# An eight-core attention and expert kernel: own rows side by side, the second norm's scale applied early

## The chip, the cores and the metric

The kernel runs on all 8 cores of one Trainium2 chip. Each core is given one of the two sequences and one quarter of its 1,024 query rows, and no core talks to another. The metric is the device time in microseconds of the slowest core. A core has five engines with a queue each: PE (TensorE), DVE (VectorE), ACT (ScalarE), POOL (GpSimd) and SP (SyncE, here for transfers only). Each works through its own list strictly in order and waits on semaphores that the others raise.

## The reference, cut to what matters

```python
x = L0_attn_summaries                                  # (2, 1024, 128)
x = x + attn(layernorm(x), Wq, bq, Wk, bk, Wv, bv, Wo, bo)   # causal, only the 8 largest scores of a row count
x = x + ffn(layernorm(x), ...)

def ffn(x):
    h = rms(x, n1_w)
    q, k, v = rms(heads(h @ wq.T), qn_w), rms(heads(h @ wk.T), kn_w), heads(h @ wv.T)   # 16 heads of 8
    ao = softmax(causal(q @ k.T * 8 ** -0.5)) @ v @ wo.T      # first 32 columns set to 0
    x = x + ao
    xf = rms(x, n2_w)
    wts = top-2 of 4 experts from softmax(xf @ gate_w.T)
    moe = sum over 4 experts of wts[:, e] * expert_e(xf)      # first 32 columns set to 0
    return x + moe
```

## The kernel before, in words

The 1,024 rows are 8 tiles of 128. A core needs the first attention for all of them, since the second attention reads keys and values of every row. Of each tile it owns 32 rows, every fourth one, so 256 in all, and only for these does it compute queries of the second attention and the experts. A group is two tiles; there are four.

What each engine does, and in which order, is one long string of words, `SCHEDULE`. Each engine walks through it and picks the words that are its own. A word such as `av.3@4` is a step, its number and the PSUM bank. A bank's next user waits until the last one was read. `SIDE` names for some steps the engine that does each number of it (`a` ACT, `v` DVE, `p` POOL).

The steps that matter here, with their lines:

- First attention, for tile n: `scores` (L1148, on PE), `top` and `choose` (L814 and L820: the 8 largest, and where they are, DVE), `exp` (L699 to L701, ACT), `select` (L828 on DVE or L650 on POOL: keeps the 8), `turn` (L1066: transposes), `takeT` (L708), `av` (L1161), `rden` and `x1` (L832, L838: divide by the sum and add the residual). The sum of the exponentials comes out of `select` on DVE, and out of a small extra exponential of the 8 values (L699) for the tiles that POOL selects.
- Second norm and projections, for group g: `stats` and `z` (L842, L850, L855: mean and variance), `zc` (L490: subtract the mean), `zT` (L1066 transposes of both tiles, L1173 and L1175 below), `takez` (L716, L717), `kq` and `v` (L1183, L1190: keys, queries, values). The rows are not divided by their deviation. For keys and queries the head norm that follows removes the scale anyway, if its small constant is scaled along (`epsu`, L616, L717, L871). Values get it as a scale when they are taken out (`takeV`, L748).
- Own rows are picked by matmuls with a 0/1 matrix `sel2`: their transposes (L1173), the matching constants (L1175), and the rows themselves (`own`, L1230, taken by ACT at L764).
- Head norm, for group g: `rms` (L864 to L880, DVE), `seed` (ACT), `kn`, `hi`, `r1`, `mid`, `lo`, `more`, `moreh`: keys and queries are split in three bf16 parts each. `keyT` and `qT` (L1199) transpose them, `takeK` (L526) and `takeQ` (L536) copy them to `kst` and `qst`.
- Row maxima of the second attention: 22 units `m` (L1221, L1223, PE), each reduced by `mr` (L904, DVE). When a group and half of the heads are done, `most` (POOL) writes the maxima beside the queries, `qT2` (L1207) transposes again, `takeQ2` (L546) copies. Below, the stretch of the units is called the m stretch.
- Second attention: 30 steps `s2` (L1244, L1249), `e2` (L760, ACT), `v2` (L1259), then `sums`, `back`, `inverse`, `heads`.
- Experts, for each half of the own rows: `proj`, `x2`, `gate`, `hb` (L1292), `down` (L1302), `out` (L1057).
- `idle` (L1110): matmuls on zeros whose result nobody reads.

The weights come in two transfers on SP's queue, behind the constants `cst` and behind a wait for the first attention's weights.

## Time and profile before

| | before |
|---|---|
| median of the runs | 110.14 us (2 runs, 110.13 to 110.15) |
| profiled execution, its own time | 110.15 us |
| its span on the slowest core (core 3) | 108.3 us |
| spans of the other cores | 106.7 to 107.1 us, core 5 108.3 us (its clock 0.984, as core 3's) |
| last weights on SP's queue | issued at 6.2 us, landed 9.6 us later |
| PE busy | 99.2 us (92%) |
| DVE busy | 84.5 us (78%) |
| ACT busy | 75.2 us (69%) |
| POOL busy | 34.3 us (32%) |

The profile is of the slowest core. Busy times are the union over an engine's instructions. A PE instruction's end is modelled, so the distance from the start of one run of matmuls to the start of the next tells more than the sum of durations. An f32 matmul shows as two records. The span starts with the first instruction; 1.85 us of the execution's own time lie outside it.

### The profile page before, as it was taken

To read this page: it belongs to the slowest core of one execution; us is meant where nothing else is said; L and a number is where in the kernel's file an instruction comes from. 1 tells how busy PE (TensorE), PEld (TensorE's weight loads), DVE (VectorE), ACT (ScalarE), POOL (GpSimd) and SP (SyncE) were. 2 spreads that over 40 slices of the span, in tenths; PEclk is the share of its full clock that TensorE was granted. 3 is DMA by queue.
4 is the path that set the end of the run, shared out by engine and by line. 5 is a ranking of instruction groups with operands and counts; after the bars stand their busy time and mean duration, and the time that the engine had idled before them with its cause. 6 is when DMAs were issued, how large, how long until landed. Compare 5 with 4: busy or idle time off the path is not lost.

```text
span 108.3 us, 3135 instructions; the slowest of 8 cores (106.7 to 108.3 us)
## 1 busy us (share of the span) xinstructions
PE 99.2 (92%) x1182; PEld 76.4 (70%) x1182; DVE 84.5 (78%) x268; ACT 75.2 (69%) x175; POOL 34.3 (32%) x97
## 2 busy tenths in 40 slices
...
GB/s 70 224 181 223 327 142 0 0 0 0 3 6 0 0 0 0 6 0 3 0 6 0 0 0 0 6 0 0 0 6 0 6 9 0 0 6 0 24 3 24
DMA packets 1855, 3.46 MB, mean 32 GB/s; under 512 B 176, under 2 KB 1456, under 8 KB 1840
## 3 DMA queue, kind: packets, MB, share of 16 engines
...
## 4 chain that ended last, share of the span: by engine, by line
PE 59%; DVE 18%; ACT 11%; issue 8%; POOL 2%; POOLq 0%
DVE mx L904 10%; PE ps L1292 8%; PE ps L1259 8%; PE ps L1148 7%; PE ps L1066 6%; PE ps L1244 4%; PE ps L1161 4%; PE ps L1302 3%; PE ps L1221 3%; PE ps L1199 2%; ACT kst L526 2%; PE ps L1132 2%; DVE qst L794 2%; PE ps L1138 2%; ACT qst L536 2%
## 5 line engine op out<-in xcount | busy, mean ns | idle before, releaser
L904 DVE TENSOR_REDUCE mx<-ps 128x1 f32<-128x768 f32 (+3 forms) x22 | 23.8, 1117 | 2.1 <-PE ps L1223 2.0
L760 ACT ACTIVATE pt<-ps 128x512 f32<-128x512 f32 (+3 forms) x30 | 19.2, 685 | 4.7 <-PE ps L1249 2.7
L1221 PE MATMUL ps<-kst,qst 128*128 128x512 bf16 (+1 forms) x48 | 13.1, 346 | 1.3 <-ACT pt L760 0.7
L1259 PE MATMUL ps<-pt,vg 128*32 128x128 f32 (+3 forms) x240 | 12.1, 308 | 0.4 <-ACT pt L760 0.4
L1244 PE MATMUL ps<-qst,kst 64*128 64x64 bf16 (+3 forms) x240 | 8.3, 196 | 2.2 <-ACT qst L546 1.3
L1244 PEld LDWEIGHTS ps<-qst,kst 64*128 64x128 bf16 x240 | 5.4, 94 | 7.0 <-issue 2.3
L627 POOL CAST pad<-mx 128x8 bf16<-128x8 f32 x8 | 2.1, 266 | 23.5 <-DVE mx L904 23.5
L1161 PE MATMUL ps<-vo,pselT 128*128 128x128 f32 x72 | 9.1, 276 | 0.0
L1148 PE MATMUL ps<-xT,qT 128*128 128x512 f32 (+3 forms) x24 | 9.0, 498 | 0.0
L650 POOL TENSOR_TENSOR psel<-prob,repl 128x512 f32<-128x512 f32 (+3 forms) x4 | 7.0, 1746 | 5.2 <-ACT prob L701 5.2
L1161 PEld LDWEIGHTS ps<-vo,pselT 128*128 128x128 f32 x72 | 8.5, 192 | 0.0
L1223 PE MATMUL ps<-cst,identb 128*128 128x256 bf16 x32 | 8.4, 273 | 0.0
L1221 PEld LDWEIGHTS ps<-kst,qst 128*128 128x128 bf16 x48 | 3.8, 97 | 5.4 <-DVE mx L904 1.8
L1259 PEld LDWEIGHTS ps<-pt,vg 128*32 128x32 f32 x240 | 5.5, 108 | 2.9 <-issue 0.6
L1110 PE MATMUL ps<-idle 128*128 128x128 bf16 x60 | 5.7, 266 | 1.8 <-DVE idle L791 1.0
L1199 PEld LDWEIGHTS ps<-identb,pad 128*128 128x128 bf16 x96 | 6.6, 110 | 1.1 <-issue 1.0
L1199 PE MATMUL ps<-identb,pad 128*128 128x128 bf16 x96 | 7.2, 242 | 0.1
L786 ACT ACTIVATE hid<-ps 128x128 f32<-128x128 f32 x22 | 5.6, 277 | 2.1 <-PE ps L1292 2.0
L546 ACT COPY qst<-ps 64x256 bf16<-64x256 bf16 x12 | 4.4, 365 | 3.6 <-PE ps L1207 3.5
L708 ACT COPY pselT<-ps 128x128 f32<-128x128 f32 (+7 forms) x8 | 5.1, 639 | 2.5 <-PE ps L1066 2.4
L1110 PEld LDWEIGHTS ps<-idle 128*128 128x128 bf16 x60 | 5.0, 123 | 2.3 <-DVE idle L791 1.0
L526 ACT COPY kst<-ps 128x1024 bf16<-128x1024 bf16 x5 | 4.9, 1026 | 2.2 <-PE ps L1199 2.2
...
## 6 DMA issues: line engine op xcount, KB each, us to landing
...
```

Source lines behind the costliest of these rows:

```text
L526: copy(kst[:, :, t * P:(t + 1) * P], bank_of("keyT", t).bitcast(BF16).rearrange("p (n k) -> p n k", n=PAIRS)).then_inc(side_signal("takeK" ...
L760: nc.scalar.activation(pt[:, n % NPT, :, :, 0:wdt], two("s2", n, 2 * CH).rearrange("p (a n q) -> p a n q", a=2, n=4)[:, :, :, 0:wdt], ACT. ...
L904: v.tensor_reduce(mx[:, g, p:p + np_], two("m", n, np_ * keys).rearrange("p (n k) -> p n k", n=np_), AX_X, ALU.max, negate=True).then_inc( ...
L1110: mm(bank_of(what, n)[:, 0:P], idle[:], idle[:], start=True, stop=True)
L1148: last = mm(bank[:, 0:wdt], qT[:, n * P:(n + 1) * P], xT[:, k0:k0 + wdt], start=True, stop=not diag)
L1161: last = mm(bank_of(what, n)[:, 0:D], pselT[:, n % 2, kb * P:(kb + 1) * P], vo[:, kb, :], start=(kb == 0), stop=(kb == n))
L1199: last = nc.tensor.transpose(bb[:, p * P:(p + 1) * P], pad[:, g, AT[i] + 2 * SLOT * p:AT[i] + 2 * SLOT * (p + 1)], identb[:])
L1221: last = mm(both[:, at:at + wdt], ql, kst[:, p + i, k0:k0 + wdt], start=True, stop=not diag)
L1223: last = mm(both[:, at + wdt - 2 * P:at + wdt], identb[:], mask_q, start=False, stop=True)
L1244: last = mm(banks[:, a, i, 0:half], kst[rr, p, kb * P:(kb + 1) * P], ql, start=(i == 0), stop=not diag, skip_group_check=True)
L1259: last = mm(bank[32 * i:32 * i + 32, :, at:at + half], vg[:, kb, 4 * quad + i, :], pt[:, n % NPT, :, i, 0:half], start=first, stop=final)
L1292: last = mm(bank_of(what, n)[:, 0:P], wt, rr, start=(q == 0), stop=(q == nr - 1))
```

## The change

Rows leave the first attention in another order. `turn` multiplies by a permutation instead of the identity: in even tiles the other 96 rows come first and the 32 own rows last, in odd tiles the own rows first. In a pair of transposed tiles the 64 own rows then lie side by side, so `takez` reads them with one overlapping pattern, and the selection matmuls L1173, L1175 and L1230 are gone. The permutations and the rows of x in that order come in a new transfer `xq` (1,280 values per partition, 640 KB), on SP's queue ahead of the weights; `cst` shrinks from 224 to 160 KB. The own rows reach `xo` by 8 small transfers on SP's queue.

`zc` now multiplies by the inverse deviation as well, which POOL works out first (`zroot`, two instructions, with a wait of DVE and POOL on it). In exchange `epsu` and its instructions, the second `z` step and the scale of the values are gone. The sum of the exponentials comes out of `av` as a 129th column of `vo`, so L699 and the accumulators of `select` are gone, and `rden` waits for `av`.

`takeK` is on ACT for all 8 tiles (before 5), `takeQ` on DVE for all 4 groups (before 2) with contiguous 64-element runs. `SCHEDULE` is new from end to end.

```diff
-        "takeK": "aaaavvav",
-        "takeQ": "vaav",
+        "takeK": "aaaaaaaa",
+        "takeQ": "vvvv",
...
-idle.0@0 lower.0 pads.0 pads.1 values.0 pads.2 pads.3 ln.0 ln.1 agg.0 root.0 idle.1@0 ln.2 ln.3 agg.1 xn.0 idle.2@0 root.1 xn.1 fold.0@0 xn.2 xT.0@1
+idle.0@0 pads.0 pads.1 root.0 ln.0 ln.1 agg.0 ln.2 ln.3 agg.1 xn.0 idle.1@0 root.1 xn.1 fold.0@4 xn.2 xT.0@6 pads.2 takefold.0 fold.1@1 takeX.0 xn.3
...
-            eng.wait_ge(z_step, Z * g + 1)
+            eng.wait_ge(zroot_ready, g + 1)
             for t in (2 * g, 2 * g + 1):
-                ins = eng.tensor_scalar(tmp[:, t, :], xs[:, t, :], mv[:, t, 0:1], None, ALU.subtract)
+                ins = eng.tensor_scalar(tmp[:, t, :], xs[:, t, :], mv[:, t, 0:1], zr[:, 1, t:t + 1], ALU.subtract, ALU.mult)
...
             sp.wait_ge(wb_in, 16)
+            sp.dma_start(xq[:].rearrange("p t d -> p (t d)"), xp).then_inc(xq_in, 16)
+            sp.dma_start(w[:, W_ATT:W_ALL], wts).then_inc(wf_in, 16)
             sp.dma_start(cst[:], place).then_inc(place_in, 16)
-            sp.dma_start(w[:, W_ATT:W_ALL], wts).then_inc(wf_in, 16)
             sp.dma_start(w2[:], wts2.rearrange("(r p) n -> p r n", p=P)).then_inc(wf_in, 16)
+
+            for t in range(NT):
+                i = t % SHARE
+                sp.wait_ge(x1_ready, t + 1)
+                at = 0 if t % 2 else P - R
+                sp.dma_start(xo[R * i:R * i + R, t // SHARE, :], xs[at:at + R, t, :]).then_inc(own_ready, 16)
...
+                elif what == "zroot":
+
+                    bt = slice(2 * n, 2 * n + 2)
+                    pool.wait_ge(z_step, n + 1)
+                    if n == 0:
+                        pool.wait_ge(half_ready, 1)
+                    pool.tensor_scalar(zr[:, 0, bt], mv[:, bt, 1], 1.0 + RMS_EPS, RMS_EPS * LN_EPS, ALU.mult, ALU.add).then_inc(zroot_step, 1)
+                    pool.wait_ge(zroot_step, n + 1)
+                    pool.tensor_tensor(zr[:, 1, bt], zr[:, 0, bt], half[:, 0:2], ALU.pow).then_inc(zroot_ready, 1)
...
-                        nc.scalar.activation(e8[:, n, :], m8[:, n, :], ACT.Exp, bias=negm[:, n:n + 1], scale=float(D) ** -0.5, accum_out=den[:, n:n + 1])
...
-                    wait_sides(dve, "select", n)
-                    v.reciprocal(rden[:, n:n + 1], den[:, n:n + 1]).then_inc(rden_ready, 1)
+                    dve.wait_ge(av_done, n + 1)
+                    v.reciprocal(rden[:, n:n + 1], bank_of("av", n)[:, D:D + 1]).then_inc(rden_ready, 1)
...
-                        last = turn(two(what, n, P * (n + 1))[:, kb * P:(kb + 1) * P], psel[:, n % 2, kb * P:(kb + 1) * P])
+                        last = nc.tensor.transpose(two(what, n, P * (n + 1))[:, kb * P:(kb + 1) * P], psel[:, n % 2, kb * P:(kb + 1) * P], xq[:, n % 2, :])
...
                     for h in range(2):
-                        turn(bank[:, h * P:(h + 1) * P], tmp[:, 2 * g + h, :])
-                    for h in range(2):
-
-                        mm(bank[:, 2 * P + h * 2 * R:2 * P + (h + 1) * 2 * R], tmp[:, 2 * g + h, :], C("sel2"), start=True, stop=True)
-                    for h in range(2):
-                        last = mm(bank[:, 3 * P:3 * P + 1], sel4(h), val[:, g, 3 * H + h:3 * H + h + 1], start=(h == 0), stop=(h == 1))
+                        last = turn(bank[:, h * P:(h + 1) * P], tmp[:, 2 * g + h, :])
...
-                elif what == "own":
-
-                    pe.wait_ge(x1_ready, 4 * n + 4)
-                    pe.wait_ge(place_in, 16)
-                    for i in range(4):
-                        last = mm(bank_of(what, n)[R * i:R * i + R, 0:D], C("sel2")[:, 0:R], xs[:, 4 * n + i, :], start=True, stop=True)
-                    last.then_inc(own_done, 1)
```

On PE, this is the place where the first attention's last scores stand, in the kernel before: tiles 5 to 7 of `turn` and `scores`, with the first group's `zT` right behind the last scores (`ps<-ident,psel` is a `turn`, `ps<-xT,qT` are scores, `ps<-vo,pselT` is an `av`, `ps<-ident,tmp` the two transposes of a `zT`).

```order
L1066 MATMUL ps<-ident,psel 128x128 x3
L1148 MATMUL ps<-xT,qT 128x512
L1148 MATMUL ps<-xT,qT 128x384
L1150 MATMUL ps<-maskb,identb 128x128
L1066 MATMUL ps<-ident,psel 128x128 x4
L1161 MATMUL ps<-vo,pselT 128x128 x3
L1148 MATMUL ps<-xT,qT 128x512 x2
L1150 MATMUL ps<-maskb,identb 128x128
L1066 MATMUL ps<-ident,tmp 128x128 x2
L1173 MATMUL ps<-cst,tmp 128x64 x2
L1175 MATMUL ps<-val,cst 128x1 x2
L1161 MATMUL ps<-vo,pselT 128x128 x4
```

The same place on PE in the changed kernel (`ps<-xq,psel` is now a `turn`, `ps<-w,zTs` the first `kq`).

```order
L1112 MATMUL ps<-idle 128x128 x6
L1150 MATMUL ps<-xT,qT 128x512 x2
L1152 MATMUL ps<-maskb,identb 128x128
L1165 MATMUL ps<-vo,pselT 128x129 x3
L1158 MATMUL ps<-xq,psel 128x128 x5
L1165 MATMUL ps<-vo,pselT 128x129 x12
L1158 MATMUL ps<-xq,psel 128x128 x13
L1068 MATMUL ps<-ident,tmp 128x128 x2
L1165 MATMUL ps<-vo,pselT 128x129 x6
L1180 MATMUL ps<-w,zTs 128x128 x3
```

All scores now stand ahead of every `av`, and the first group's `zT` has moved from right behind the last scores to behind `av.0` to `av.4` (3 and 12 blocks) and `turn.4` to `turn.6` (5 and 13 blocks).

On DVE, this is the m stretch of the kernel before from the sixth unit on (`mx<-ps` is an `mr`, `kst<-ps` a `takeK`, `qst<-ps 64x8x2x32` a `takeQ`, `qst<-ps 64x4x2x32` a `takeQ2`, `kq<-kq,pad` an `r1`).

```order
L546 COPY qst<-ps 64x4x2x32 x2
L904 TENSOR_REDUCE mx<-ps 128x2
L526 COPY kst<-ps 128x8x128 x2
L509 TENSOR_TENSOR kq<-kq,pad 128x384
L521 COPY pad<-pad 128x3x16x8 x2
L893 COPY pad<-pad 128x2x16x8
L894 COPY pad<-pad 128x16x8
L904 TENSOR_REDUCE mx<-ps 128x1 x3
L536 COPY qst<-ps 64x8x2x32 x2
L526 COPY kst<-ps 128x8x128
L926 COPY avs<-ps 128x256
L904 TENSOR_REDUCE mx<-ps 128x1 x6
```

The same stretch of DVE's list in the changed kernel (`qst<-ps 64x8x64` is now a `takeQ`).

```order
L906 TENSOR_REDUCE mx<-ps 128x4
L906 TENSOR_REDUCE mx<-ps 128x2 x2
L521 COPY pad<-pad 128x3x16x8 x2
L509 TENSOR_TENSOR kq<-kq,pad 128x384
L540 COPY qst<-ps 64x8x64 x2
L550 COPY qst<-ps 64x4x2x32 x2
L895 COPY pad<-pad 128x2x16x8
L896 COPY pad<-pad 128x16x8
L906 TENSOR_REDUCE mx<-ps 128x1 x3
L540 COPY qst<-ps 64x8x64 x2
L906 TENSOR_REDUCE mx<-ps 128x1 x5
L928 COPY avs<-ps 128x256
```

The three key copies have left DVE's m stretch, and the copies `takeQ.2` and `takeQ.3` stand there where before there was one.

## Rows read from the trace of the kernel before

**Rows 1.** Spans and granted TensorE clock of two cores.
```profile
core 0: 106.8 us, clock 1.000
...
core 3: 108.3 us, clock 0.984
```

**Rows 2.** Chain of work that ended last, share of the span by engine.
```profile
PE 59%; DVE 18%; ACT 11%; issue 8%; POOL 2%; POOLq 0%
```

**Rows 3.** Stretches: length, PE, PEld, DVE, ACT, POOL busy (instructions), clock, DMA.
```profile
0.00:9.00 9.00, 7.20 (x75) 6.57 (x75) 6.54 (x25) 2.97 (x8) 6.61 (x44) 1.00 0.66 162
...
20.00:30.00 10.00, 10.00 (x74) 8.17 (x73) 9.61 (x26) 8.97 (x19) 4.34 (x8) 1.00 0.00 1
...
83.00:106.30 23.30, 23.00 (x398) 19.91 (x394) 13.40 (x80) 17.20 (x53) 1.11 (x2) 1.00 0.02 6
```

**Rows 4.** The stretch 53 to 59 us in short windows, core 3.
```profile
53.00:56.00 3.00, 1.69 (x32) 0.94 (x33) 2.96 (x10) 2.13 (x5) 2.02 (x5) 0.97 0.00 0
56.00:59.00 3.00, 3.00 (x31) 2.37 (x24) 2.20 (x3) 1.32 (x3) 1.15 (x4) 0.50 0.03 5
```

**Rows 5.** The whole m stretch up to 74 us on undisturbed core 1, one window.
```profile
45.00:74.00 29.00, 24.45 (x316) 15.20 (x314) 26.22 (x47) 20.12 (x44) 7.78 (x20) 1.00 0.00 1
```

**Rows 6.** PE's instructions in time: start us, us, engine, line, operation, tiles, count.
```profile
16.59 1.25 PE L1148 MATMUL ps<-xT,qT 128*128 128x512 f32 x4
...
24.32 0.56 PE L1173 MATMUL ps<-cst,tmp 128*128 128x64 f32 x4
...
25.13 1.14 PE L1161 MATMUL ps<-vo,pselT 128*128 128x128 f32 x8
...
27.31 0.83 PE L1183 MATMUL ps<-w,zTs 128*128 128x128 f32 x6
...
33.55 1.04 PE L1066 MATMUL ps<-ident,psel 128*128 128x128 f32 x8
34.43 3.51 PE L1161 MATMUL ps<-vo,pselT 128*128 128x128 f32 x30
37.78 0.38 PE L1066 MATMUL ps<-ident,tmp 128*128 128x128 f32 x2
...
45.39 0.28 PE L1221 MATMUL ps<-kst,qst 128*128 128x256 bf16 x1
...
77.41 0.40 PE L1244 MATMUL ps<-qst,kst 64*128 64x128 bf16 x8
77.74 0.40 PE L1207 MATMUL ps<-identb,pad 128*128 128x128 bf16 x4
```

**Rows 7.** DVE's instructions in time.
```profile
17.93 0.83 DVE L814 MAX8 m<-ps 128x8 f32<-128x640 f32 x1
...
26.70 1.22 DVE L820 MATCH_REPLACE8 repl<-m,ps 128x1024 f32<-128x1024 f32 x1
...
32.12 1.03 DVE L871 SCALAR_TENSOR_TENSOR val<-val,epsu 128x48 f32<-128x48 f32 x1
...
48.94 1.22 DVE L904 TENSOR_REDUCE mx<-ps 128x2 f32<-128x1024 f32 x1
...
80.72 1.22 DVE L904 TENSOR_REDUCE mx<-ps 128x1 f32<-128x1024 f32 x1 [0.84 <-PE ps L1223]
```

**Rows 8.** POOL's instructions in time.
```profile
5.35 0.72 POOL L571 TENSOR_TENSOR sm<-sm,half 128x2 f32<-128x2 f32 x1
...
30.73 2.37 POOL L650 TENSOR_TENSOR psel<-prob,repl 128x1024 f32<-128x1024 f32 x1 [0.67 <-ACT prob L701]
```

**Rows 9.** Groups of instructions by line: count, then busy us, mean ns of one.
```profile
L526 ACT COPY kst<-ps 128x1024 bf16<-128x1024 bf16 x5 | 4.9, 1026 | 2.2 <-PE ps L1199 2.2
...
L526 DVE COPY kst<-ps 128x1024 bf16<-128x1024 bf16 x3 | 2.1, 692 | 0.8 <-PE ps L1199 0.8
...
L536 DVE COPY qst<-ps 64x512 bf16<-64x512 bf16 x4 | 1.7, 419 | 0.1
```

**Rows 10.** L871 on DVE: count, duration ns min/median/max, first and last start.
```profile
L871 DVE SCALAR_TENSOR_TENSOR val<-val,epsu x4: 198/205/1033, 32.1 to 51.7; 128x48 f32<-128x48 f32 x4
```

More of the change, by code:

```diff
@@ L145 @@
 MOST = 2
-Z = 2
+Z = 1
 Y = 3
@@ L173 @@
-z.5 rden.7 seed.0 turn.7@4 takekq.1 rms.2 rms.3 eps.2 av.6@0 rms.4 takeT.7 rms.5 kn.1 kn.0 takeV.0 av.7@1 rms.6 hi.0 x1.6 seed.1 stats.6 r1.0 moreh.0
-rms.7 rms.8 mid.0 zT.2@0 rms.9 x1.7 takez.2 stats.7 z.6 lo.0 own.0@1 own.1@2 zc.3 hi.1 v.1@3 z.7 more.0 takeO.0 kq.2@0 eps.3 takeO.1 r1.1 takeV.1 y.0
-keyT.0@1 mid.1 moreh.1 keyT.1@2 takekq.2 lo.1 y.1 more.1 zT.3@3 takeK.0 root.3 rms.10 keyT.2@0 rms.11 takeK.1 keyT.3@1 y.2 qT.0@4 takeK.2 takeQ.0
-qT.1@2 most.0 v.2@5 takeQ.1 m.0@6 takez.3 mr.0 takeK.3 kq.3@0 v.3@2 seed.2 m.1@3 takekq.3 rms.12 kn.2 rms.13 qT2.0@1 rms.14 mr.1 m.2@6 takeV.2
```

187 lines of the change are left out of this document (92 added, 95 removed).

## The prediction

> **What bounds the kernel now.** I read the spans of the cores first, then the chain that ended last, then the busy times by stretch, and last each engine's instructions in time.
>
> The spans show that the profiled core is no ordinary one. Core 3 took 108.3 us and so did core 5; the other six took about 106.8, as core 0 did [rows 1]. On core 3 the granted clock fell to 0.50, the lower level of 1.2 GHz, between 56 and 59 us, right after three microseconds in which PE was busy for 1.69 only [rows 4]. That cost 108.3 - 106.8 = 1.5 us, and since the time is that of the slowest core, these 1.5 us are in the 110.15.
>
> The chain is PE's for 59% and DVE's for 18% [rows 2]. By stretch there are three parts. From 20 to 30 us PE is full and DVE almost (9.61 of 10) [rows 3]: the first attention. From the first unit of the m stretch (45.39) [rows 6] to its last reduction (80.72 + 1.22 = 81.9) [rows 7] DVE sets the pace: on core 1, which kept its clock, it was busy for 26.22 of 29.00 us, and PE for 24.45, so PE idled 4.55 us there [rows 5]. From 83 us on PE is full again, 23.00 of 23.30 [rows 3]. So a saving on PE counts ahead of 45 us and behind the m stretch, and a saving on DVE counts inside it, until PE is full.
>
> **The change, part by part.**
>
> *PE work that goes.* L1173 and L1175 take from 24.32 to 25.13, 0.81 us for one group [rows 6], 3.2 us for four. The eight matmuls of the own rows (L1230) are a quarter as wide in their weights; I put them at 0.07 us each against the 0.81 / 4 = 0.2 of one of those, 0.6 us. Together 3.8 us. The 129th column makes each `av` block less than 1% longer; one block of 128 columns takes (37.78 - 34.43) / 15 = 0.22 us, so 36 of them gain under 0.1 us. A transposed block is 0.88 / 8 = 0.11 us before [rows 6] and still one block through a permutation, which costs the same. This 3.8 us isn't the sum; it bounds it later on.
>
> *Start.* The memset of the values' columns, some 1 us on DVE, leaves the head of its list. The first rows of x had landed by then, but the second block is awaited from DRAM, so at most half a microsecond comes of it. I take 0.4; the stretch 0 to 9 shows PE idle for 1.8 us there anyway [rows 3].
>
> *First attention.* In the new order all small scores and the values' projections precede `scores.4`. From `q.1` on these are 0.5 (q.1) + 2.6 (scores 0 to 3) + 0.4 (transposes) + 0.9 + 1.1 + 0.9 (vo, q, vo) + 0.1 = 6.5 us of PE work, from about 8.4 us to 14.9. So `scores.4`, 1.3 us long, ends near 16.2; before it began at 16.59 and ended near 17.9 [rows 6]. From there DVE needs the eight operations `top` and `choose` of tiles 4 to 7. Before they took from 17.93 to 26.70 + 1.22 = 27.9 us [rows 7], 10.0 us, with about 1.8 us of other tiles' `x1`, `stats` and `zc` between them. In the new list only one `rden` and `x1` stand between, 0.4 us. So the last `choose` ends at 16.2 + 10.0 - 1.8 + 0.4 = 24.8 instead of 27.9. PE follows: from the end of `scores.7`, near 22.5, it has `av.0` to `av.4` (15 blocks, 3.3 us) and `turn.4` to `turn.6` (18 blocks, 2.0) ahead of `zT.0`. The first group's `kq` then starts near 29.4, 2.1 us **later** than now (27.31) [rows 6]; but the last `av`, behind 21 more blocks of `av`, 8 of `turn`, two `kq` and one `v`, ends near 36.8 instead of 37.8.
>
> *The seam.* `zroot` is new. Its tensor_tensor is the operation of L571, 0.72 us [rows 8], its tensor_scalar some 0.2; with two handovers I take 1.1 us a group. For groups 0 and 1 other DVE work (`select.6`, several `x1`) covers it; for group 3 nothing does, but its rows are due late. In return DVE loses a step of `z`, ACT loses `epsu` and four small exponentials (L699), and `takez` shrinks from 384 to 320 columns. Group 0 needs about 9 us from `kq` to its first unit by the sum of its steps (copies 0.9, `rms` with its seed 2.1, `kn` 0.9, three splits 2.5, transposes 0.9, two `takeK` at 1.0) plus queueing; with ACT's `takeT.7` and a second `takekq` in front of `hi.0` I get the first unit at 42.3 instead of 45.4. It doesn't hold. The second unit needs group 1, whose head norm waits on POOL for `kn` and `lo` and then for four key copies in one row on ACT, at 1.03 us each [rows 9]. I reach 47.3 for it, so the second `mr` starts at 48.0 against 48.94 now [rows 7]. DVE's queue can't pass it. **Taken: -0.9 us; bounds: -3.1 (all of the first unit's lead) and +2.1 (group 0's delay passed on).**
>
> *DVE in the m stretch, from the second `mr` on.* Three key copies leave: 3 x 0.69 = -2.1 us. `takeQ` stands there twice instead of once; a pair took 2 x 0.42 = 0.84 [rows 9], the new contiguous form perhaps 0.65, so +0.45 (bounds: +0.8 at the old price, 0 if the two take what one took). Part of group 2's and 3's `rms` and one `r1` are done ahead of the second `mr`, -1.1; one `inverse` with `heads` moves in, +0.35. Sum -2.4. All 22 reductions stay, 1.1 us each on average. The price is on ACT, where three more `takeK` (3.1 us) and two `takeQ` fewer (-2.3) stand; `keyT.4` to `keyT.7` then wait for ACT, between exponentials. I allow 0.9 us more DVE idle for it. The last reduction ends 0.9 + 2.4 - 0.9 = 2.4 us earlier.
>
> *Behind it.* Ahead of the last unit the new list has four more `s2` steps, 0.33 us each by the distance 77.41 to 77.74 [rows 6], 1.3 us, and one `v2`, `back` and `aoT`, about as much again. Half of these 2.4 us I count, 1.2, since PE is already full in the last units.
>
> *Transfers.* `xq` adds 640 KB ahead of the weights. DMA moved 162 GB/s on average over the first 9 us [rows 3], so 640 KB are 4 us more, and the weights, landed at 6.2 + 9.6 = 15.8 us before, land near 20; they are first used by `kq.0` at 29. `xq` itself is due at the first `turn`, near 15 us, and should land near 11. The 8 own-row transfers have over 5 us until `y.0`. All at nothing; if `xq` came late, every microsecond past 15 would be paid in full.
>
> **Sum: -0.9 - 2.4 + 0.9 - 1.2 = -3.6 us**, from 110.15 to 106.5 (the runs' median is 110.14, so nothing is to be corrected). Against PE's bound: it says that of 3.8 us of removed work nearly all is gained, with PE's idle time about unchanged, which is what a list with the same two bounds should do. The clock's 1.5 us stay in.
>
> **A rule weighed.** At 32.12 us L871 took 1.03 us on DVE and ended with POOL's L650 (30.73 + 2.37 = 33.10) [rows 7, 8]; the median of its kind is 0.2 [rows 10]. In the new list DVE's `select.6` (1.1 us) and `zc.0` run when POOL has `select.7`. By this row the later one stands until the other is through, 0.8 us there, and up to the 2.37 us of a whole L650 if they start together. The Trainium skill, "SBUF — State Buffer", section "Who interferes with whom", has the same: a DVE instruction with two SBUF inputs, or one in a two-port mode, and a GpSimd instruction share a port pair as an exclusive lock, and the loser blocks for the whole instruction. By that rule one such meeting would make the sum 106.5 plus what is left of `select.7`; the trace agrees at 32.12 us.
>
> **Rivals.**
>
> 1. *The clock doesn't fall this time* (or falls where it costs nothing). For it: core 0 and five more kept it [rows 1]. Against: the m stretch keeps its pockets, and between 38 and 47 us I count only 5.8 us of PE work in 9.4. Time: 106.5 - 1.5 = 105.0. If the seam also delivers more of its 3.1 us: down to 103.
>
> 2. *POOL and DVE block each other at the seam.* `select.7` lasts 2.37 us [rows 8]; if it, or the DVE operation that meets it, stands for the whole of it, everything behind moves by up to 2.4 us: 106.5 + 2.4 = 108.9. A second fall of the clock gives 108.0, and so does a seam at zero with 0.6 us more idle. All near or within 2%.
>
> 3. *The other side: POOL becomes the bound at the seam.* Its list there is `select.7` 2.4, four `zroot` of 1.1, `zc.2` 1.2, `kn.1` 1.4. If each `zroot` stands uncovered in the chain of its group, 4 x 1.1 = 4.4 us are added, and PE, which waits, gains nothing from lost work: 110.15 + 4.4 = 114.5. It decides once the first unit starts later than 45.4 + 2.2 = 47.6. Against: POOL was busy 4.34 of 10 us from 20 to 30 [rows 3], and I find the covers named above.
>
> 4. *Nothing moves*: the removed work lay where PE had slack, and the m stretch starts when it did. Against it speaks DVE's own -2.4.
>
> **How the numbers follow.** My own sum, 106.5: 0.42. Rival 1, 103 to 105.2: 0.24. Rival 2, 4 and mixtures, 107.5 to 110.2: 0.26. Rival 3, above 112.3: 0.08. Two per cent of 110.14 is 2.2 us, about what a measurement of this kernel tells from no change. Faster by more (under 107.9): 0.42 + 0.24 and a small part of rival 2, 0.70. Within: 0.22. Slower: 0.08. The range 103.2 to 110.2 leaves out rival 3 and the ends of rivals 1 and 2, together less than 0.2; its ends are the seam's bounds, with and without the clock's 1.5.
>
> **What would show it.** Start: `scores.4` ends near 16.2 and the last `choose` near 24.8. Seam: `kq.0` near 29.4, the last `av` done by 36.8, the first unit at 42.3, the second `mr` at 48.0. m stretch: its last reduction near 79.5 on a core with the dip, 78 without; `takeQ` pairs of 0.65. Removed work: PE's busy time about 95.5. It would be wrong if `turn` through `xq` took more than 0.11 a block, if DVE waited on a `zr` tile for more than a microsecond, if PE waited for `xq`, or if ACT's `takeK` made DVE idle for over 2 us more than now.

## The result, and the profile after

The changed kernel takes 111.52 us (median of 27 runs, 110.22 to 112.81) where the kernel before took 110.12 on the same chips. The ratio is 1.010, 95% interval 1.007 to 1.013: no gain, a small loss, where the prediction had 106.5. The profiled execution took 110.48 us, and its parts below are set against it. In some executions one die, or both, shows a lower clock and takes some per cent longer; the ratios leave such runs out, the medians don't.

The spans of two cores, the ones to put beside [rows 1]:

```profile
core 2: 105.7 us, clock 0.996
core 3: 108.7 us, clock 0.984
```

Core 2 is now the exception: the other seven lie between 107.4 and 108.7 us, and all of those show a fall of the clock. Before, two of eight did. The chain that ended last, beside [rows 2]:

```profile
PE 53%; DVE 14%; issue 11%; POOL 10%; ACT 7%; DMA 3%; DVEq 0%; POOLq 0%
```

GpSimd went from 2% of the chain to 10%. That is the first hint, since GpSimd is busy for only 35% of the span. The same stretches of core 3 as in [rows 3], then two that hold the seam between the two attentions:

```profile
0.00:9.00 9.00, 7.37 (x61) 6.67 (x62) 5.72 (x24) 3.21 (x8) 5.18 (x32) 1.00 0.69 156
20.00:30.00 10.00, 8.82 (x63) 6.99 (x63) 9.03 (x22) 7.80 (x11) 6.23 (x8) 1.00 0.02 4
83.00:106.30 23.30, 23.25 (x399) 20.22 (x399) 14.69 (x82) 17.44 (x53) 2.45 (x6) 1.00 0.02 6
...
28.00:35.00 7.00, 4.64 (x34) 4.22 (x33) 5.20 (x14) 3.09 (x4) 4.55 (x5) 0.89 0.05 13
35.00:40.00 5.00, 5.00 (x39) 5.00 (x38) 3.01 (x16) 2.70 (x7) 2.48 (x4) 0.82 0.03 7
```

PE, which was full from 20 to 30 us, is busy for 8.82 of 10 there and for 4.64 of 7 from 28 to 35, and its clock falls right after, to 0.82 on average over the next five. What it waited for is in its instructions in time (core 3, beside [rows 6]):

```profile
32.22 0.41 PE L1068 MATMUL ps<-ident,tmp 128*128 128x128 f32 x2 [2.32 <-DVE tmp L490]
...
34.20 1.49 PE L1180 MATMUL ps<-w,zTs 128*128 128x128 f32 x6
...
40.14 1.98 PE L1165 MATMUL ps<-vo,pselT 128*128 128x129 f32 x16
...
47.57 0.27 PE L1218 MATMUL ps<-kst,qst 128*128 128x256 bf16 x1
```

A wait of 2.32 us for `zc.0` (L490), and then `kq.0` (L1180), which takes 1.49 us instead of 0.83. DVE, beside [rows 7]:

```profile
15.82 1.57 DVE L842 SCALAR_TENSOR_TENSOR psel<-repl,prob 128x384 f32<-128x384 f32 x1 [0.35 <-DVE repl L834]
...
25.19 1.22 DVE L834 MATCH_REPLACE8 repl<-m,ps 128x1024 f32<-128x1024 f32 x1
...
27.51 1.07 DVE L842 SCALAR_TENSOR_TENSOR psel<-repl,prob 128x896 f32<-128x896 f32 x1
...
29.45 2.62 DVE L490 TENSOR_SCALAR tmp<-xs,mv,zr 128x128 f32<-128x128 f32 x2 [0.54 <-POOL zr L633]
...
53.56 2.36 DVE L906 TENSOR_REDUCE mx<-ps 128x2 f32<-128x1024 f32 x2
...
83.83 1.23 DVE L906 TENSOR_REDUCE mx<-ps 128x1 f32<-128x1024 f32 x1 [0.89 <-PE ps L1220]
```

And POOL, beside [rows 8]:

```profile
14.40 2.58 POOL L658 TENSOR_TENSOR xq<-xq,bvo 128x512 f32<-128x512 f32 x2
...
27.62 1.01 POOL L631 TENSOR_SCALAR zr<-mv 128x2 f32<-128x2 f32 x1 [2.59 <-DVE mv L861]
28.71 0.71 POOL L633 TENSOR_TENSOR zr<-zr,half 128x2 f32<-128x2 f32 x1
29.39 2.34 POOL L667 TENSOR_TENSOR psel<-prob,repl 128x1024 f32<-128x1024 f32 x1
```

Laid side by side these two lists show three meetings. `select.2` (DVE, 15.82) took 1.57 us; with nothing beside it, it takes 0.56 (e3 below). It lies against the second half of POOL's bias additions, which end at 16.98. `zroot.0` (POOL, 27.62) took 1.01 us for 2 columns, and 0.19 to 0.21 for every other group; it ended at 28.63, `select.6` on DVE at 28.58. And `zc.0` (DVE, 29.45) took 2.62 us, and 0.57 for group 1; it ended at 32.07, and `select.7` on POOL at 31.73. In each the instruction that came second ended shortly behind the first, by 0.41, 0.05 and 0.34 us, and its own duration in the profile holds the wait. All eight cores show 2.62 us for `zc.0`. At the first meeting two cores show the other order. On cores 2 and 6 the selection starts ahead of the second bias addition; it takes 0.73 and 0.76 us there, and POOL's two additions take 2.88 and 2.87 instead of 2.58. DVE's and POOL's rows on core 2:

```profile
15.21 0.73 DVE L842 SCALAR_TENSOR_TENSOR psel<-repl,prob 128x384 f32<-128x384 f32 x1
...
14.20 2.88 POOL L658 TENSOR_TENSOR xq<-xq,bvo 128x512 f32<-128x512 f32 x2
```

Three groups of instructions, beside [rows 9]:

```profile
L526 ACT COPY kst<-ps 128x1024 bf16<-128x1024 bf16 x8 | 7.8, 1021 | 2.4 <-PE ps L1196 2.4
...
L490 DVE TENSOR_SCALAR tmp<-xs,mv,zr 128x128 f32<-128x128 f32 x6 | 4.1, 726 | 0.5 <-POOL zr L633 0.5
...
L540 DVE COPY qst<-ps 64x512 bf16<-64x512 bf16 x8 | 3.3, 418 | 0.1
```

The m stretch is compared from the start of the second reduction to the start of the last, since a window by the clock ([rows 5]) holds other work in the two kernels. Core 1 of the kernel before:

```profile
48.97:79.15 30.18, 26.05 (x350) 14.76 (x349) 28.31 (x46) 20.13 (x39) 7.78 (x20) 1.00 0.01 2
```

Core 2 of the changed kernel:

```profile
50.58:80.86 30.28, 27.82 (x405) 16.59 (x406) 27.12 (x46) 22.23 (x40) 7.03 (x26) 1.00 0.01 2
```

### The profile page after: what moved, and what is told of

The parts are those of the page before. It is cut to its first block, busy times and chain, and to the rows that moved or that the text cites. A ratio compares the mean times of both kernels' runs of the same rounds, so it can differ in the third digit from the quotient of the medians.

```text
span 108.7 us, 3032 instructions; the slowest of 8 cores (105.7 to 108.7 us)
## 1 busy us (share of the span) xinstructions
PE 95.4 (88%) x1134; PEld 73.9 (68%) x1134; DVE 86.7 (80%) x262; ACT 73.0 (67%) x160; POOL 37.6 (35%) x101
## 4 chain that ended last, share of the span: by engine, by line
PE 53%; DVE 14%; issue 11%; POOL 10%; ACT 7%; DMA 3%; DVEq 0%; POOLq 0%
PE ps L1249 9%; PE ps L1282 7%; PE ps L1218 6%; PE ps L1234 6%; PE ps L1165 5%; DMA xs<-in_x 3%; PE ps L1196 3%; PE ps L1180 3%; PE ps L1068 2%; POOL xq L658 2%; DVE mx L906 2%; PE ps L1220 2%; PE ps L1150 2%; PE ps L1292 2%; PE ps L1158 1%
## 5 line engine op out<-in xcount | busy, mean ns | idle before, releaser
L906 DVE TENSOR_REDUCE mx<-ps 128x1 f32<-128x768 f32 (+3 forms) x22 | 23.9, 1123 | 3.0 <-PE ps L1220 2.7
L1249 PE MATMUL ps<-pt,vg 128*32 128x128 f32 (+3 forms) x240 | 11.1, 300 | 0.0
L1165 PE MATMUL ps<-vo,pselT 128*128 128x129 f32 x72 | 10.3, 298 | 0.0
L1165 PEld LDWEIGHTS ps<-vo,pselT 128*128 128x128 f32 x72 | 9.6, 211 | 0.5 <-issue 0.3
L526 ACT COPY kst<-ps 128x1024 bf16<-128x1024 bf16 x8 | 7.8, 1021 | 2.4 <-PE ps L1196 2.4
L644 POOL CAST pad<-mx 128x8 bf16<-128x8 f32 x8 | 1.9, 234 | 20.6 <-DVE mx L906 20.6
L1196 PE MATMUL ps<-identb,pad 128*128 128x128 bf16 x96 | 6.6, 219 | 1.3 <-DVE pad L896 1.3
L1112 PE MATMUL ps<-idle 128*128 128x128 bf16 x60 | 6.3, 277 | 1.2 <-DVE idle L803 1.0
L1196 PEld LDWEIGHTS ps<-identb,pad 128*128 128x128 bf16 x96 | 5.5, 98 | 2.5 <-DVE mx L906 1.5
L717 ACT ACTIVATE prob<-ps,negm 128x128 f32<-128x128 f32 (+7 forms) x8 | 5.9, 733 | 1.4 <-DVE repl L834 0.8
L1112 PEld LDWEIGHTS ps<-idle 128*128 128x128 bf16 x60 | 5.5, 127 | 1.7 <-DVE idle L803 1.0
L1158 PE MATMUL ps<-xq,psel 128*128 128x128 f32 x36 | 5.4, 277 | 1.2 <-ACT prob L717 1.1
```

Of the source, the lines that this page charges most:

```text
L526: copy(kst[:, :, t * P:(t + 1) * P], bank_of("keyT", t).bitcast(BF16).rearrange("p (n k) -> p n k", n=PAIRS)).then_inc(side_signal("takeK" ...
L906: v.tensor_reduce(mx[:, g, p:p + np_], two("m", n, np_ * keys).rearrange("p (n k) -> p n k", n=np_), AX_X, ALU.max, negate=True).then_inc( ...
L1112: mm(bank_of(what, n)[:, 0:P], idle[:], idle[:], start=True, stop=True)
L1165: last = mm(bank_of(what, n)[:, 0:D + 1], pselT[:, n % 2, kb * P:(kb + 1) * P], vo[:, kb, :], start=(kb == 0), stop=(kb == n))
L1196: last = nc.tensor.transpose(bb[:, p * P:(p + 1) * P], pad[:, g, AT[i] + 2 * SLOT * p:AT[i] + 2 * SLOT * (p + 1)], identb[:])
L1249: last = mm(bank[32 * i:32 * i + 32, :, at:at + half], vg[:, kb, 4 * quad + i, :], pt[:, n % NPT, :, i, 0:half], start=first, stop=final)
```

## Experiments

The theory was: the meetings of POOL and DVE at the seam, above all `select.7` with `zc.0`, hold group 0 up, and PE's wait behind it costs the clock on top. Rivals: the new chain over `zroot` costs the time, whatever else lies there; ScalarE's three more key copies do; the clock alone does.

Every kernel ran beside the kernel before. "Lag" is the time from the start of the last MATCH_REPLACE8 to the start of the first reduction of the m stretch, read from each core's instructions in time; it leaves out what happened earlier. Of `SCHEDULE` the diffs show only the words around an edit.

| kernel | last MATCH_REPLACE8 starts, 8 cores | lag | median us | ratio to before, 95% |
|---|---|---|---|---|
| before | 26.7 to 27.1 | 19.8 | 110.12 | 1 |
| after | 23.8 to 25.2 | 23.8 to 24.0 (seven cores), 22.4 (core 2) | 111.52 | 1.010 (1.007 to 1.013) |
| e1 select.7 on DVE | 23.8 to 24.9 | 21.5 | 107.96 | 0.977 (0.972 to 0.983) |
| e2 idle matmuls at the seam | 23.6 to 26.2 | 22.4 | 110.15 | 0.989 (0.980 to 0.999) |
| e3 bias later | 23.9 to 25.8 | 23.9 to 24.0 (six), 22.4 (two) | 109.68 | 0.995 (0.991 to 0.999) |
| e4 e1 without zroot | 23.6 to 25.2 | 20.6 | 108.28 | 0.981 (0.976 to 0.987) |
| e5 old sides | 23.8 to 25.1 | 22.4 to 24.0 | 114.19 | 1.032 (1.025 to 1.039) |
| e6 before, new sides | 26.7 to 27.1 | 19.8 | 109.66 | 0.996 (0.992 to 1.000) |
| e7 select.7 waits for zc.0 | 23.7 to 25.2 | 20.8 to 21.1 | 107.41 | 0.980 (0.974 to 0.986) |
| e8 zc.0 first | 23.6 to 25.6 | 22.1 | 108.31 | 0.983 (0.977 to 0.989) |
| e9 e7, e3, longer warming | 23.8 to 25.4 | 20.8 to 20.9 | 106.96 | 0.972 (0.968 to 0.976) |
| e10 longer warming | 23.6 to 25.6 | 22.4 to 24.0 | 110.66 | 1.005 (1.001 to 1.009) |
| e11 before, idle matmuls | 26.7 to 27.2 | 19.8 | 109.62 | 0.994 (0.991 to 0.997) |
| e12 e7, e3, values first, 36 idle | 24.5 | 20.8 to 20.9 | 106.81 | 0.975 (0.969 to 0.980) |

### e1: select.7 on DVE

```diff
-        "select": "vvvpppvp"}
+        "select": "vvvpppvv"}
```

> The changed kernel (110.5 us in its profiled execution, 1.010 times before) with the last selection, 128x1024, on VectorE instead of GpSimd. Theory (at the seam between the two attentions GpSimd's selection, 2.34 us, holds up VectorE's zc.0, 2.62 us instead of 0.57; TensorE then waits 2.3 us and its clock falls): zc.0 takes about 0.57 us, TensorE's wait ahead of zT.0 is under 0.7 us, the clock between 28 and 40 us stays at 1.00 on most cores, kq.0 starts at about 31.5 us (34.2), and the time falls by 2.1 us of wait plus 0.5 to 1.5 us of clock, less the 1.2 us that VectorE now pays for the selection: 107.5 us, 106.5 to 109. Rival A (the zroot chain itself, z to zc over GpSimd, 2 us, is what costs): zc.0 is short, but the time stays above 109.5. Rival B (the loss is made later, where ScalarE copies the keys): 110 to 110.5, kq.0 earlier but the second reduction still at 53 us.

DVE of core 3:

```profile
28.42 0.60 DVE L490 TENSOR_SCALAR tmp<-xs,mv,zr 128x128 f32<-128x128 f32 x2 [0.54 <-POOL zr L633]
28.94 1.22 DVE L842 SCALAR_TENSOR_TENSOR psel<-repl,prob 128x1024 f32<-128x1024 f32 x1
```

`zc.0` takes 0.60 us, PE's wait ahead of `zT.0` is 0.31 us, every core has a clock of 0.999 or 1.000, and the time fell by 3.3% against the changed kernel, with DVE doing 1.2 us more. The zroot chain was untouched, so rival A falls, and so does rival B. But the edit also removed an exponential of 1.15 us from ScalarE and made the selection 1.1 us shorter. e7 takes these away.

### e7: select.7 waits for zc.0

```diff
+                    if n == 7:
+                        wait_sides(pool, "zc", 0)
                     pool.tensor_tensor(psel[:, n % 2, 0:wdt], prob[:, n % 2, 0:wdt], repl[:, n % 2, 0:wdt], ALU.subtract).then_inc(side_signal("select", n), 1)
```

> The changed kernel with one wait more: GpSimd's select.7 waits until VectorE's zc.0 is done; it stays on GpSimd, with its two exponentials on ScalarE. Theory (the two hold each other up when they overlap): zc.0 takes 0.57 us instead of 2.62, TensorE's wait ahead of zT.0 falls from 2.3 us to about 0.3, kq.0 starts 2 us earlier (7.6 to 7.8 us behind the last MATCH_REPLACE8 instead of 9.1), the clock stays up, select.7 ends 0.65 us later than before; the time falls by 1 to 2.5 us, to 108 to 109.5, though select.7 may hold up another operation with two inputs of VectorE behind it. Rival (zc.0 was slow for another reason, as its own new form with two factors): zc.0 stays above 2 us and the time at 110.5 or more.

POOL and DVE of core 3 (its line numbers are two higher):

```profile
30.07 2.35 POOL L669 TENSOR_TENSOR psel<-prob,repl 128x1024 f32<-128x1024 f32 x1 [0.81 <-DVE tmp L490]
```

```profile
29.30 0.60 DVE L490 TENSOR_SCALAR tmp<-xs,mv,zr 128x128 f32<-128x128 f32 x2 [0.54 <-POOL zr L633]
29.82 0.60 DVE L855 SCALAR_TENSOR_TENSOR xs<-ps,rden,xq 128x128 f32<-128x128 f32 x2
30.34 0.48 DVE L859 BATCH_NORM_STATS2 st<-xs 128x6 f32<-128x128 f32 x2
```

No work was moved or taken away, a wait was **added**, and the time fell from 1.010 to 0.980 of before. So it is the overlap itself that cost the time. The expectation was 108 to 109.5; it was better, as `select.7` then held up nothing: the two `x1` (L855), one input in PSUM and one in SBUF, and BATCH_NORM_STATS2 ran at full speed beside it. The Trainium skill has this in "SBUF — State Buffer", section "Who interferes with whom": what contends with GpSimd is a VectorE instruction with two SBUF inputs or one in a two-port mode, which `tensor_scalar` can enter, and one with at most one SBUF input outside those modes does not. The rows agree on both sides: `zc.0`, a tensor_scalar within SBUF, 2.62 against 0.60 us; L855, 0.60 us for two with or without `select.7`.

### e2: idle matmuls in the wait

```diff
-IDLE = [(30, None, 0), (8, "ln_step", 2), (8, "agg_done", 2), (6, "xn_ready", 1), (4, "xT_done", 1), (4, "q_done", 1)]
+IDLE = [(30, None, 0), (8, "ln_step", 2), (8, "agg_done", 2), (6, "xn_ready", 1), (4, "xT_done", 1), (4, "q_done", 1), (40, None, 0)]
-zT.0@5
+idle.6@5 zT.0@5
```

> The changed kernel with 40 idle matmuls between turn.6 and zT.0, where TensorE waits 2.32 us: its data still comes at 32.1 us, but TensorE doesn't stand still. If the fall of the clock after that wait (0.84 in 30:35, 0.69 in 35:38) is a cost of its own, the clock stays at 1.00 until 40 us, kq.0 starts at 32.5 us instead of 34.2, and the time is 1.5 us lower: 109.0. Rival (the clock is slack there, VectorE and GpSimd set the pace): 110.0 to 110.6 although the clock stays up; if the clock falls all the same, 110.5.

The first of the two stretches of core 3 shown above (length, PE, PEld, DVE, ACT, POOL busy, clock, DMA), in this kernel:

```profile
28.00:35.00 7.00, 6.98 (x82) 6.74 (x81) 6.08 (x20) 2.53 (x6) 4.09 (x6) 1.00 0.05 13
```

The clock is 1.00 on all eight cores, `kq.0` takes 0.83 us, and `zc.0` still 2.63. The lag is 22.4 to 22.5 us on all cores instead of 23.8 to 24.0 on seven: **the fall of the clock cost 1.6 us**, and core 2 of the changed kernel, which had the same 2.32 us of waiting but kept its clock, says the same with its 22.4. So the wait was followed by the fall on seven cores of eight. The time moved by 1.4 us (110.15), not to the 109.0 expected, and the interval is wide; in the profiled run the slowest core is core 2 with 108.1 us, which was late from its start (see e10).

### e3: the second bias addition later

```diff
-select.2 bias.1 turn.1@4
+select.2 turn.1@4
-x1.0 negm.7 takeT.3
+x1.0 negm.7 bias.1 takeT.3
```

> The changed kernel with GpSimd's second bias addition (1.27 us) moved from ahead of the first selections to behind negm.7, where GpSimd is idle. Theory (it holds up VectorE's selection of 128x384, 1.57 us instead of 0.53): that selection takes 0.5 to 0.6 us, scores.4's maximum starts at 16.4 us instead of 17.3, the last MATCH_REPLACE ends 0.9 us earlier at 25.5, and the time is 0.9 us lower, 109.6. Rival (the maxima wait for TensorE's scores or for select.7's chain, not for VectorE): the last MATCH_REPLACE ends at 26.2 to 26.4 and the time stays at 110.3 to 110.6.

DVE of core 3, `select.2` and the last MATCH_REPLACE8:

```profile
15.69 0.56 DVE L842 SCALAR_TENSOR_TENSOR psel<-repl,prob 128x384 f32<-128x384 f32 x1 [0.35 <-DVE repl L834]
...
24.24 1.21 DVE L834 MATCH_REPLACE8 repl<-m,ps 128x1024 f32<-128x1024 f32 x1
```

`select.2` is back at 0.56 us, the last MATCH_REPLACE8 starts at 23.9 to 24.4 us on all cores but one (core 4, see e10) instead of 24.5 to 25.2 on six of eight, and the time is 109.68: 0.9 us was right for the profiled runs (110.48 to 109.60), and the rival is out. By the medians it is 1.8 us, as only 2 of the 12 runs belong to the higher group that the changed kernel has in 15 of 27 (see e10); why, no run shows. The two bias additions are old work; that they met `select.2` came from the new order.

### e4: e1 without the root of each group

```diff
+            pool.memset(zr[:, 1], 1.0).then_inc(zroot_ready, 1)
-            eng.wait_ge(zroot_ready, g + 1)
+            eng.wait_ge(z_step, g + 1)
+            eng.wait_ge(zroot_ready, 1)
-                elif what == "zroot":
...
```

> The kernel of e1 (select.7 on VectorE) without the root of each group: the factor is 1 from the start, zc waits for the means alone and GpSimd's two operations a group are left out, so the normed rows are only centred, not scaled. It prices the new chain z, GpSimd twice, zc. Theory (it is on the path at group 0: 0.16 us, 1.01 us, 0.71 us and the way back, with VectorE idle 0.54 us): zc.0 follows select.6 and x1.2 at once, choose.7 to kq.0 is 7.1 to 7.3 us instead of 7.8, and the time is 0.5 to 0.7 us below e1: 107.3. Rival (the zroot chain costs its whole 1.9 us, as z.0 ends 2.0 us ahead of zc.0): 106.1. Rival (VectorE's order alone sets it): as e1, 107.9.

From the start of the last MATCH_REPLACE8 to `kq.0` it is 7.1 us instead of 7.8, and the spans are 103.7 to 105.3 instead of 104.7 to 105.9: the chain over POOL costs 0.6 us up to `kq.0` and 1.0 by the lag (20.6 against 21.5); the theory had 0.5 to 0.7. This kernel leaves the scaling by the deviation out, so its normed rows are only centred. The medians (108.28 against 107.96) don't show it; four of the six runs lie over a microsecond above the profiled one. That zroot is a term of its own rests on the traces, not on the ratio.

### e5 and e6: the sides of the copies

e5 puts the old sides into the changed kernel, e6 the new ones into the kernel before:

```diff
-        "takeK": "aaaaaaaa",
-        "takeQ": "vvvv",
+        "takeK": "aaaavvav",
+        "takeQ": "vaav",
```

> The changed kernel with the copies of the keys and queries put back where before has them (three of eight key copies and two of four query pairs the other way round between ScalarE and VectorE), in the changed order. Rival B (ScalarE's three more key copies hold up the first maxima: m.1 waits 1.47 us on kst): the waits on kst go, the second reduction starts 1 us earlier than 53.6, time 109.3 or less. Theory (the loss is at the seam, ahead of them): the time is as it was or higher, 110.3 to 112, as VectorE gets 2.1 us of work back in the stretch in which it has the most.

> The kernel before with only the new sides of the copies: all eight key copies on ScalarE, all four query pairs on VectorE, everything else as before. The prediction's sum had 2.1 us less and 0.45 us more of VectorE's work, and 0.9 us of it given back as idle time: 0.75 us lower, 109.4. If what the old sides cost in the new order (3.2 to 3.6 us) is a property of the sides alone, this kernel is 3 us faster than before: 107. If ScalarE's copies in before's order come late for the maxima (takeV still has its scale on ScalarE there), 110 to 112.

Second and last reduction of e5, core 2:

```profile
51.68 2.35 DVE L906 TENSOR_REDUCE mx<-ps 128x2 f32<-128x1024 f32 x2
...
83.23 1.23 DVE L906 TENSOR_REDUCE mx<-ps 128x1 f32<-128x1024 f32 x1 [0.89 <-PE ps L1220]
```

The same core of the changed kernel has 50.58 and 80.86, with the first reduction equal (46.19 and 46.23). So in the new order the new sides are worth 1.1 us ahead of the second reduction and 1.3 behind it. With 114.19 us e5 lies above both of its forecasts. Part of that is the clock, which fell a second time on some cores: on core 0 it was 0.83 from 50 to 55 us and 0.72 from 55 to 58, behind a wait of PE of 2.65 us for ACT's key copies. In the order of before they are worth 0.2 us at the last reduction (78.9 against 79.15) and 0.4% of the time, which is at the edge of its interval. The interval, 0 to 0.9 us, holds the 0.75 us of the first forecast and rules out the 3 us of the second and the loss of the third: the value of a side depends on the list it stands in.

### e8: zc.0 ahead of select.6

```diff
-stats.1 z.0 rden.3 select.6 turn.5@3 x1.2 rden.4 turn.6@1 zc.0 takeT.5 select.7 x1.3 zT.0@5 x1.4 takeT.6 av.5@0 stats.2 stats.3 z.1 takez.0
-kq.0@7 rden.5
+stats.1 z.0 rden.3 turn.5@3 x1.2 rden.4 x1.3 x1.4 zc.0 select.6 takeT.5 zT.0@5 takez.0 select.7 turn.6@1 kq.0@7 takeT.6 av.5@0 stats.2 stats.3 z.1
+rden.5
```

with the edits of e1 and e3.

> The changed kernel with three edits at once: select.7 on VectorE (e1), the second bias addition behind negm.7 (e3), and zc.0 and its transposes ahead of select.6 and turn.6, so that GpSimd's first zroot operation (1.01 us, 0.19 where VectorE is free) does not lie beside a selection. Theory: zroot.0 takes 0.2 us, zc.0 starts 3.4 us behind the last MATCH_REPLACE8 instead of 4.3, kq.0 at 30.3 us, the last MATCH_REPLACE8 starts at 24.1 on all cores, the first maximum at 44.8, time 106.4 (105.8 to 107.2). Rival (turn.6, which comes 1.5 us later now, and av.6 and av.7 behind it set the end of the attention): as e1, 107.5 to 108.

POOL of core 3, and then PE:

```profile
24.13 1.27 POOL L658 TENSOR_TENSOR xq<-xq,bvo 128x512 f32<-128x512 f32 x1
26.65 0.19 POOL L631 TENSOR_SCALAR zr<-mv 128x2 f32<-128x2 f32 x1 [1.25 <-DVE mv L861]
```

```profile
29.74 0.95 PE L1158 MATMUL ps<-xq,psel 128*128 128x128 f32 x7 [0.59 <-DVE psel L842]
30.53 0.83 PE L1180 MATMUL ps<-w,zTs 128*128 128x128 f32 x6
```

`zroot.0` takes 0.19 us once no selection lies beside it, and `kq.0` starts 6.3 us behind the last MATCH_REPLACE8, 1.4 less than in e1. Yet the lag is 22.1 us, 0.6 more: `turn.6` started about 2 us later (29.74; in e1 it ends the row that starts at 27.05 with six blocks of `turn.5`, 0.11 us each), and the last `av` was done 0.6 us later. The rival's mechanism was right; the time, 108.31, lies 0.3 us above its range and 1.9 above the theory's 106.4. The meeting of `zroot.0` with `select.6` costs less than the way around it.

### e10: longer warming at the start

```diff
-IDLE = [(30, None, 0)
+IDLE = [(40, None, 0)
```

> The changed kernel with only 40 idle matmuls instead of 30 at the start. On some cores the first rows come late (first BATCH_NORM_STATS2 at 4.05 to 4.25 us instead of 3.3 to 3.9), TensorE stands still for 0.24 to 0.45 us, its matmuls then take about 1.6 times as long until 10 us and the first MAX8 starts at 10.8 to 11.2 instead of 9.2 to 9.9. Theory (this is why the changed kernel's runs lie at 110.5 and at 111.9): all first MAX8 start before 10 us and the runs lie at 110.3 to 110.7, the ratio is 1.002 to 1.006 instead of 1.010. Rival (late rows cost that time however busy TensorE is): the runs still lie in two groups and the ratio is 1.01.

The runs of the changed kernel lie in two groups, 15 of 27 above 111.4 us and the rest at 110.2 to 110.8. In each of the higher runs at least one core takes 109.7 us or more, in the others none takes more than 109.0. A cause may be a core like this one (e2, core 2). Its rows of PE at the start, and then its first maximum on DVE:

```profile
4.60 1.03 PE L1112 MATMUL ps<-idle 128*128 128x128 bf16 x8 [0.25 <-DVE st L815]
...
9.03 1.00 PE L1112 MATMUL ps<-idle 128*128 128x128 bf16 x8
```

```profile
10.83 0.30 DVE L828 MAX8 m<-ps 128x8 f32<-128x128 f32 x1 [0.85 <-PE ps L1152]
```

Core 3 of the same run has on PE

```profile
7.61 0.61 PE L1112 MATMUL ps<-idle 128*128 128x128 bf16 x8
```

and its first MAX8 at 9.40. Eight idle matmuls take 1.00 us or 0.61. (The granted clock reads 1.00 in both.) With 40 idle matmuls no first MAX8 of e10 is later than 10.40 (10.83, 11.17 and 11.05 in e2, e3 and e8), but in e9, with the same 40, one is at 10.90. All 12 runs of e10 lie between 109.58 and 110.87. The expectation that all first MAX8s start before 10 us failed. The ratio, 1.005 (1.001 to 1.009), fits the forecast, though its interval touches that of the changed kernel. So the start is the likely cause of the higher group, not a shown one: e10 has none of it in 12 runs, but e3, with 30 idle matmuls, has it in only 2 of 12, and that its runs had such a core is not shown, as one run per kernel has a trace, and in the changed kernel's all cores start before 10 us.

### e11: idle matmuls in the kernel before

```diff
-s2.0@3 mr.4
+idle.6@3 s2.0@3 mr.4
```

> The kernel before with 20 idle matmuls ahead of its first second-pass scores (s2.0), where TensorE waits 0.93 us for ScalarE's queries at 53.2 us and where on three of eight cores the clock fell to 0.50 between 56 and 59. If that wait makes the fall, all cores have a clock of 1.00 and a span of 106.8, and the time is 108.9 (ratio 0.987 to 0.991). Rival (the fall has another cause): spans of 108.3 stay on some cores, ratio 0.997 to 1.003.

The windows of [rows 4], core 3:

```profile
53.00:56.00 3.00, 2.54 (x48) 1.89 (x45) 2.72 (x9) 1.47 (x3) 2.02 (x5) 1.00 0.00 0
56.00:59.00 3.00, 2.66 (x50) 1.84 (x52) 2.83 (x5) 2.44 (x6) 1.16 (x4) 1.00 0.02 5
```

(The expectation speaks of three cores with a fall; in the traced run of before there were two.) The fall is gone on every core, and the spans are 107.4 to 107.8: 0.9 less than the two slow cores of before, 0.6 more than the others, since 20 idle matmuls end 0.65 us after the data they bridge. The ratio is 0.994 instead of the 0.987 to 0.991 expected. In both kernels a wait of PE was followed by the fall, 0.93 us on two cores of eight and 2.32 us on seven, and with idle matmuls in the wait no core had it. The same wait doesn't always bring the fall: from 53 to 56 us all eight cores of before have PE busy for 1.58 to 1.69 us.

### e9 and e12: a version that beats both

e9 has the edits of e7, e3 and e10. e12 has those of e7 and e3, 36 idle matmuls, and DVE's clearing of `vg` where before has it:

```diff
-idle.0@0 pads.0 pads.1 root.0 ln.0
+idle.0@0 pads.0 pads.1 values.0 root.0 ln.0
-agg.2 q.1@5 values.0 root.2
+agg.2 q.1@5 root.2
```

> The changed kernel with three small edits: select.7 waits for zc.0 (e7), the second bias addition behind negm.7 (e3), and 40 idle matmuls instead of 30 at the start, so that TensorE doesn't stand still until the first rows' means. Theory: the last MATCH_REPLACE8 starts at 23.7 to 24.2 us on every core (24.6 to 25.2 on most cores in e7), the first maximum at 44.5 to 45.0 us, spans 104.0 to 104.5; time 106.3 (105.8 to 106.9) and no run above 107.3. Rival (after e7 the attention's start has slack): as e7, 107.4.

> The kernel of e7 and e3 together, with VectorE's 0.97 us of clearing vg put back ahead of the first means, as before has it (there the first MAX8 starts at 9.50 to 9.86 us on every core; in e9 between 9.38 and 10.90, and the slowest core decides), and 36 idle matmuls at the start. Theory: first MAX8 between 9.5 and 9.9 on all cores, last MATCH_REPLACE8 at 23.8 to 24.2, spans 104.0 to 104.6, time 106.2 and no run above 106.8. Rival (the rows' late arrival, with the 640 KB more that are loaded at the start, decides whatever VectorE does first): first MAX8 still spreads by over 1 us, time 106.9 as e9.

Spans of e12, core 3 and the longest:

```profile
core 3: 104.9 us, clock 1.000
...
core 5: 105.0 us, clock 0.999
```

e9 gives 106.96 us, 0.972 of before (0.968 to 0.976) and 0.7 us above its forecast, with first MAX8s still spread from 9.38 to 10.90. In e12 they start at 9.89 to 9.96 on all eight cores, and its six runs lie within 0.25 us, 106.74 to 106.99. They are 0.6 us above the forecast; up to 0.4 of it is that 9.9 came and not 9.5. In its own series e12 is 0.975 of before; the two can't be told apart. With `vg` cleared first, DVE is busy until 4.3 us anyway and the first rows have always landed by then; without it each core starts when its rows come. Against the changed kernel e12's edits bring 3.7 us by the profiled runs (110.48 to 106.79), 3.9 by the ratios and 4.7 by the medians, in which the higher group of runs counts too. None of them takes work away.

## Why the prediction was wrong

The marks it named, in us (core 2 of the changed kernel kept its clock):

| | predicted | after, core 3 | after, core 2 | e12, core 3 |
|---|---|---|---|---|
| last MATCH_REPLACE8 ends | 24.8 | 26.4 | 25.0 | 25.7 |
| kq.0 starts | 29.4 | 34.2 | 32.4 | 31.1 |
| last av done | 36.8 | 42.0 | 39.2 | 38.3 |
| first unit of m | 42.3 | 47.6 | 44.7 | 43.8 |
| second reduction | 48.0 | 53.6 | 50.6 | 49.6 |
| last reduction ends | 79.5 with the dip, 78.0 without | 85.1 | 82.1 | 81.3 |

**First attention: right in kind.** `scores.4` ended at 16.28 (16.2 predicted). The last choose came 1.6 us later than predicted on core 3 and 0.2 on core 2. The difference is `select.2`'s meeting with the bias addition (1.0 us, e3), which on core 2 fell on POOL instead, and the start: the 0.4 us I gave the moved memset didn't come (first MAX8 9.86 against 9.51 before), and it opened the start to late rows instead (e10, e12).

**The seam: the step that failed.** From the last choose's end to `kq.0` I had 4.6 us and the kernel takes 7.8. The failing sentence is "for groups 0 and 1 other DVE work (`select.6`, several `x1`) covers it". This DVE work doesn't cover `zroot.0`, it holds it up (1.01 us for 0.19), and then `zroot.0` releases `zc.0` and `select.7` within 0.06 us of each other (29.45 and 29.39), since both queues wait for the same POOL instruction. The mechanism stood in the text, with the right row and nearly the right price: "up to the 2.37 us of a whole L650 if they start together". It was 2.05 us. What was wrong was to keep it as a rival when the list made it certain: POOL has `zroot.0` and `select.7` in one row, and DVE's next instruction waits for the first of the two. It happened on 8 of 8 cores. Of these 2.05 us the first reduction feels 1.6 (lag 22.4 against 20.8, e2 and e7). The term of the sum, -0.9 us with bounds of -3.1 and +2.1, came out as +4.6 on core 3 (second reduction at 53.56 against 48.94) and as +1.6 on core 2 (50.58 against 48.97), which had neither the fall of the clock nor a late last choose. None of the signs of being wrong that I had named came: DVE's wait for `zr`, for one, was 0.54 us and not over 1.

**The clock.** My sum kept the 1.5 us at 56 to 59 us. They went from there, and 1.6 us came back at the seam, on seven cores instead of two. Rival 2 said so ("a second fall of the clock gives 108.0"), but as an alternative to the wait, where it was its consequence (e2). Rival 1, no fall, is what e12 has, at 106.8 instead of 105.0: it still has `zroot.0`'s 0.8 us and DVE's 0.54 us of waiting behind it, and its last choose ends 0.9 us later than predicted.

**The m stretch and what is behind it: the sum right by luck, both terms wrong.** Between second and last reduction the undisturbed core of before needs 30.2 us (48.97 to 79.15) and core 2 of after 30.3. Predicted were 1.5 us less. Behind the last reduction's start before needs 27.65 us and after 24.8, 2.8 less, where 1.2 were predicted. Together 2.7 us in both. By the two windows above DVE has 1.2 us less to do between the two reductions (27.12 against 28.31), half of the 2.4 I had, and is idle for 1.3 us more (3.16 against 1.87), where I had 0.9. PE does 1.8 us more in that stretch (27.82 against 26.05). I had counted 2.4 us of `s2` and `v2` work moved ahead of the last unit and taken half; all of it came back behind, and 0.4 more. That the two misses cancel is chance, and what DVE's added idle time comes from is not shown. Single terms: the `takeQ` pair cost 0.84 us as the strided one did, not 0.65 (0.42 each in [rows 9], 418 ns now); with eight `takeK` on ACT, PE waits 1.47 us ahead of unit 1, but 2.85 with the old sides (e5), which cost 2.4 us more in all.

**What was as predicted.** PE's busy time 95.4 (95.5); blocks through `xq` 0.11 us; `xq` landed 6.1 us after its issue at 4.9 and the weights at 19.9, and nothing waited for them.

**The sum.** Against the forecast core 3 is 5.6 us late at the second reduction and takes the 31.5 us of the forecast from there to the end of the last, though the forecast had a dip in them and the kernel none; behind it gains 1.5 (23.6 us of span where the forecast left 25.1): 106.5 + 5.6 - 1.5 = 110.6, profiled 110.48. Take away what e7, e2 and e3 price, 1.6 + 1.6 + 0.9, and 106.4 are left; e12 measures 106.81. Rival 3 (POOL as the bound, 114.5) did not happen, though its sign, a first unit behind 47.6, was all but reached on core 3 (47.57): one `zroot` was held up, not four. Rival 4 (nothing moves) did not either: PE gained, as e12 shows, and the seam took it back.
